# A two-layer attention kernel: other-half g, h and q copied raw in one ScalarE activation, q stacked later by GpSimd, opening reordered

## The diff under test

The loads bring block 4 of x before the weights for u, and both first blocks are projected and stacked before the product of those weights. The warm-up products are four instead of two. For a block of the other half the weight matrix now gives g, h, q, k in this order (two more 32-column parts are loaded), so that ScalarE takes k's high part and then g, h and q together, unrounded, in one 96-row activation. The q of these blocks is stacked by GpSimd in three operations: block 4 after the third piece of xt is split, the others before steps 22, 70 and 134 of the main loop. VectorE's q remainder for these blocks is gone. The row tiles 20 to 31 of the opening each get one additional product of the same kind into their bank, overwritten by the real one. The products of u for the last block all stand before `turn_max(0)`, and the last two of four splits of u are done by VectorE alone (`take_u`). Weights and factor of block 0 move from the opening to steps 6 and 8. Two small ranges of slots and three letters of `SPLITS` change.

```diff
+WARM_FROM, ROW_WARM = 20, 1
+Q_STACKS = (22, 70, 134)
...
+plan("act", 6, "weights", 0)
+plan("dve", 8, "factor", 0)
...
+        raw = sb("raw", [STACK, OWN])
+        gh0 = raw[0:2 * D, :]
...
             load_x(ARRIVAL[0])
+            load_x(ARRIVAL[1])
             eng.dma_start(w_vn_sb[:, :, :], w_vn).then_inc(wu_in, 16)
...
+            def stack_q(unit):
+                cut, done = at(unit), 3 * (unit - NOWN)
+                q = raw[2 * D:STACK, at(unit - NOWN)]
+                eng.wait_ge(qk_hi, 2 * ARRIVAL.index(unit) + 2)
+                eng.tensor_copy(qs[2 * D:3 * D, cut], q).then_inc(q_stacked, 1)
+                eng.wait_ge(q_stacked, done + 1)
+                eng.tensor_tensor(qs[D:2 * D, cut], q, qs[2 * D:3 * D, cut].bitcast(F32), ALU.subtract)\
+                   .then_inc(q_stacked, 1)
+                eng.wait_ge(q_stacked, done + 2)
+                eng.tensor_copy(qs[0:D, cut], qs[2 * D:3 * D, cut].bitcast(F32)).then_inc(q_stacked, 1)
+                eng.wait_ge(q_stacked, done + 3)
...
+            eng.wait_ge(xt_ok, 3)
+            stack_q(NOWN)
             for i in range(3, XT_FIRST):
                 split_xt(i)
...
+                if t in Q_STACKS:
...
+                    stack_q(NOWN + 1 + Q_STACKS.index(t))
...
+                if NOWN <= unit < NBLK and (s, c) == (0, 0):
+                    eng.wait_ge(q_stacked, 3 * (unit - NOWN + 1))
...
+                for _ in range(ROW_WARM if WARM_FROM <= k < FIRST_ROWS else 0):
+                    eng.matmul(row_bank(k), qs[0:STACK, 0:P], keys[0:STACK, at(c)], start=True, stop=True)
...
-            for _ in range(2):
+            for _ in range(4):
                 eng.matmul(mx[:, 0, :], zeros[:, 0:P], zeros, start=True, stop=True)
             eng.wait_ge(wqk_in, 16)
             project_qk(0)
+            project_qk(1)
...
-                for s in range(SUB if i < NBLK - 1 else SUB // 2):
+                for s in range(SUB):
                     project_u(i, s)
...
             turn_max(0)
-            project_u(NBLK - 1, 2)
             for t in range(AHEAD):
                 scores(t)
-                if t == 1:
-                    project_u(NBLK - 1, 3)
...
-                if n >= NOWN:
-                    eng.activation(gh0[:, at(n - NOWN)], st[2 * D:4 * D, i % 2, :], ACT.Copy)
-                eng.activation(ks[0:k_rows, at(n)], st[0:k_rows, i % 2, :], ACT.Copy).then_inc(qk_hi, 1)
-                eng.activation(qs[0:D, at(n)], st[q_from:q_from + D, i % 2, :], ACT.Copy).then_inc(qk_hi, 1)
+                if n < NOWN:
+                    eng.activation(ks[0:2 * D, at(n)], st[0:2 * D, i % 2, :], ACT.Copy).then_inc(qk_hi, 1)
+                    eng.activation(qs[0:D, at(n)], st[2 * D:3 * D, i % 2, :], ACT.Copy).then_inc(qk_hi, 1)
+                else:
+                    eng.activation(ks[0:D, at(n)], st[3 * D:4 * D, i % 2, :], ACT.Copy).then_inc(qk_hi, 1)
+                    eng.activation(raw[:, at(n - NOWN)], st[0:STACK, i % 2, :], ACT.Copy).then_inc(qk_hi, 1)
...
             maximum(0)
-            split_u(2)
+            take_u(2)
+            take_u(3)
```

More of the change, by code:

```diff
@@ L57 @@
 EARLY = ((8, 0, 5, 3, 15, 29),
-         (8, 5, 6, 7, 6, 15),
+         (8, 5, 6, 7, 9, 15),
          (8, 6, 7, 7, 20, 22),
@@ L150 @@
         if p + 1 < NOWN:
-            a, b = (11, 27) if own else (7, 23)
+            a, b = (11, 27) if own else (7, 24)
             a = max(a, SKEW - 7) if unit == 0 else a
@@ L227 @@
 SPLITS = ("daacbccccccccccccccccadaccccccccccccccacaccaccabccbdbdccbcacccac"
-          "ccdbacacccccacccacccaccaacbbacccacaccccccccccbaaccacacccacaccccc"
-          "ccccacacacccacccacccccacacccacccacccccccacccacacccacbccdccacccad"
+          "cdcbacacccccacccacccaccaacbbacacccaccccccccccbaaccacacccacaccccc"
+          "ccacacacacccacccacccccacacccacccacccccccacccacacccacbccdccacccad"
           "cccaawaaaaaaaadacaadbccaaacdbabbaadacacabacaaaabaacdcaacaaaaaaaa")
@@ L255, in build @@
         u_st = sb("u_st", [P, KT, P], F32R)
-        gh0 = sb("gh0", [2 * D, OWN])
+        raw = sb("raw", [STACK, OWN])
+        gh0 = raw[0:2 * D, :]
         y = sb("y", [P, CT, QB])
@@ L272, in build @@
         fold = sb("fold", [P, 3 * D])
-        w_all_sb = sb("w_all_sb", [P, CT, 5 * D])
+        w_all_sb = sb("w_all_sb", [P, CT, 7 * D])
         w_fgh_sb = sb("w_fgh_sb", [P, CT, 3 * D])
@@ L334, in build @@
         qk_psum, qk_hi, qk_lo = sem("qk_psum"), sem("qk_hi"), sem("qk_lo")
-        q_copied, k_copied = sem("q_copied"), sem("k_copied")
+        q_copied, k_copied, q_stacked = sem("q_copied"), sem("k_copied"), sem("q_stacked")
         u_psum, u_hi, u_ok = sem("u_psum"), sem("u_hi"), sem("u_ok")
@@ L367, in x_of, with lows @@
             return x_own[:, :, at(n)] if n < NOWN else x_oth[:, :, at(n - NOWN)]
+        def lows(m):
+            return sum(2 if n < NOWN else 1 for n in ARRIVAL[:m])
         def fg_steps(m):
@@ L387, in _ @@
             load_x(ARRIVAL[0])
+            load_x(ARRIVAL[1])
             eng.dma_start(w_vn_sb[:, :, :], w_vn).then_inc(wu_in, 16)
             eng.dma_start(w_fgh_sb[:, :, :], w_fgh).then_inc(wu_in, 16)
-            for i in range(1, NBLK):
+            for i in range(2, NBLK):
                 load_x(ARRIVAL[i])
@@ L423, in copy_qk @@
             def copy_qk(i):
-                cut = at(ARRIVAL[i])
-                eng.wait_ge(qk_hi, 2 * i + 2)
-                if ARRIVAL[i] >= NOWN:
+                n, cut = ARRIVAL[i], at(ARRIVAL[i])
+                if n >= NOWN:
+                    eng.wait_ge(qk_hi, 2 * i + 1)
                     eng.tensor_copy(ks[D:2 * D, cut], ks[0:D, cut].bitcast(F32)).then_inc(k_copied, 1)
-                    eng.wait_ge(k_copied, sum(n >= NOWN for n in ARRIVAL[:i + 1]))
-                eng.tensor_copy(qs[2 * D:3 * D, cut], qs[0:D, cut].bitcast(F32)).then_inc(q_copied, 1)
-                eng.wait_ge(q_copied, i + 1)
+                    eng.wait_ge(k_copied, n - NOWN + 1)
+                else:
+                    eng.wait_ge(qk_hi, 2 * i + 2)
+                    eng.tensor_copy(qs[2 * D:3 * D, cut], qs[0:D, cut].bitcast(F32)).then_inc(q_copied, 1)
+                    eng.wait_ge(q_copied, n + 1)
+            def stack_q(unit):
[9 more added lines that the diff above has]
+                eng.wait_ge(q_stacked, done + 3)
             for i in range(NBLK):
@@ L444, in _ @@
                     split_xt(XT_FIRST + t // XT_PIECE)
+                if t in Q_STACKS:
+                    eng.wait_ge(xt_ok, min(XT_FIRST + t // XT_PIECE + 1, KT // XT_PIECE))
+                    if "pool" in LO[:t]:
+                        eng.wait_ge(lo_ok["pool"], nth(LO, "pool", t - 1))
+                    stack_q(NOWN + 1 + Q_STACKS.index(t))
                 if t == 24:
@@ L478, in project_qk @@
                 n = ARRIVAL[i]
-                cols = slice(0, 3 * D) if n < NOWN else slice(D, 5 * D)
+                cols = slice(0, 3 * D) if n < NOWN else slice(3 * D, 7 * D)
                 rows = cols.stop - cols.start
@@ L482, in project_qk @@
                 if i >= 2:
-                    eng.wait_ge(qk_lo, 2 * (i - 1))
+                    eng.wait_ge(qk_lo, lows(i - 1))
+                    eng.wait_ge(qk_hi, 2 * (i - 1))
                 for k in range(CT):
@@ L720, in _ @@
             mm.then_inc(wu_psum, 1)
-            project_qk(1)
             k = 0
             for i in range(NBLK):
[L725 to L728, removed]
+                eng.wait_ge(qk_lo, lows(i + 1))
+                if ARRIVAL[i] < NOWN:
+                    eng.wait_ge(q_copied, ARRIVAL[i] + 1)
+                else:
+                    eng.wait_ge(k_copied, ARRIVAL[i] - NOWN + 1)
                 if i + 2 < NBLK:
@@ L780, in stack_hi @@
                 eng.wait_ge(qk_psum, i + 1)
-                q_from, k_rows = (2 * D, 2 * D) if n < NOWN else (D, D)
-                if n >= NOWN:
-                    eng.activation(gh0[:, at(n - NOWN)], st[2 * D:4 * D, i % 2, :], ACT.Copy)
-                eng.activation(ks[0:k_rows, at(n)], st[0:k_rows, i % 2, :], ACT.Copy).then_inc(qk_hi, 1)
-                eng.activation(qs[0:D, at(n)], st[q_from:q_from + D, i % 2, :], ACT.Copy).then_inc(qk_hi, 1)
+                if n < NOWN:
+                    eng.activation(ks[0:2 * D, at(n)], st[0:2 * D, i % 2, :], ACT.Copy).then_inc(qk_hi, 1)
+                    eng.activation(qs[0:D, at(n)], st[2 * D:3 * D, i % 2, :], ACT.Copy).then_inc(qk_hi, 1)
+                else:
+                    eng.activation(ks[0:D, at(n)], st[3 * D:4 * D, i % 2, :], ACT.Copy).then_inc(qk_hi, 1)
+                    eng.activation(raw[:, at(n - NOWN)], st[0:STACK, i % 2, :], ACT.Copy).then_inc(qk_hi, 1)
             def split_u(m):
@@ L886, in _ @@
             stack_hi(0)
+            stack_hi(1)
             eng.wait_ge(wu_psum, 1)
             eng.activation(w_u[:, :, :], acc_own[:, 0, 0:CT * 2 * D], ACT.Copy).then_inc(wu_ok, 1)
-            stack_hi(1)
             k = 0
@@ L898, in _ @@
                     split_u(i // 2 - 1)
```

(32 more changed lines are left out.)

## What the kernel has to compute

```python
# layer 0
q, k, v = Wq @ x, Wk @ x, Wv @ x              # 32, 32 and 256 rows
x1 = gamma0 * (v @ softmax(q.T @ k, -1).T) + x
# layer 1
f, g, h = Wf @ x1 + bf, Wg @ x1 + bg, Wh @ x1 + bh   # 32 rows each
x0 = h @ softmax(f.T @ g, -1).T
out = gamma1 * (Wv1 @ x0 + bv1) + x1
```

## Baseline

| | value |
|---|---|
| median of the runs | 633.63 us |
| the profiled execution | 634.26 us, span 632.5 us on the slowest core |
| TensorE (PE) busy | 595.6 us, 94% of the span |
| VectorE (DVE) busy | 446.0 us, 71% |
| ScalarE (ACT) busy | 479.0 us, 76% |
| GpSimd (POOL) busy | 416.9 us, 66% |
| chain that ended last | PE 74%, DVE 11%, ACT 10%, issue 3%, DMA 1% |
| mean granted TensorE clock | 0.962 to 0.973 by core |

### Its profile

The page is one execution under the profiler, slowest core; times in us unless marked ns, Lnnn a source line. Parts: engine busy times, 40 slices in busy tenths (PEclk is TensorE's granted clock), DMA queues, the critical chain, the costliest instruction groups (busy, mean ns, idle before and its releaser), DMA issues.

```text
span 632.5 us, 7853 instructions; the slowest of 8 cores (629.0 to 632.5 us)
## 1 busy us (share of the span) xinstructions
PE 595.6 (94%) x2546; PEld 401.6 (63%) x2546; DVE 446.0 (71%) x756; ACT 479.0 (76%) x1044; POOL 416.9 (66%) x343
## 2 busy tenths in 40 slices
PE   6999989999989999998999999999979999999896
PEld 3777667677767767775877777687746444444342
DVE  1895888887877778767788777478458747778332
ACT  1997889999889999879989978967658435445561
POOL 3266887985457868776778857675739357447593
PEclk9995999999999999999999999999999799999999
DMA  8910000000000000000000000000000000000001
GB/s 217 310 61 2 0 1 1 1 1 1 0 2 0 2 1 1 1 2 0 1 1 1 0 2 0 1 1 2 0 1 1 1 0 2 17 18 18 17 18 50
DMA packets 5032, 11.87 MB, mean 19 GB/s; under 512 B 800, under 2 KB 1152, under 8 KB 4480
## 3 DMA queue, kind: packets, MB, share of 16 engines
q1 hardware_dynamic: 4992, 11.37, 5.8%
HBM read 9.28 MB, written 2.10 MB: 18 GB/s over the span
## 4 chain that ended last, share of the span: by engine, by line
PE 74%; DVE 11%; ACT 10%; issue 3%; DMA 1%; SPq 0%; ACTq 0%
PE mx L517 12%; PE acc_own L565 8%; PE st L545 8%; PE acc_own L566 8%; PE acc_own L567 8%; PE acc L658 7%; DVE negmax L956 7%; PE acc L580 4%; PE acc L581 4%; ACT mx L798 3%; PE st L634 2%; PE acc_own L634 2%; PE aux L589 2%; ACT e_t L832 1%; DMA x_own<-in_x 1%
## 5 line engine op out<-in xcount | busy, mean ns | idle before, releaser
L455 POOL TENSOR_TENSOR p_lo<-e_t,p_hi 128x512 fp32r<-128x512 f32 x227 | 290.3, 1297 | 124.2 <-DVE p_hi L989 76.8
L956 DVE TENSOR_REDUCE negmax<-mx 128x1 f32<-128x512 f32 x368 | 247.5, 686 | 118.6 <-PE mx L517 117.0
L798 ACT ACTIVATE mx<-mx,negmax 128x512 f32<-128x512 f32 x240 | 160.3, 668 | 39.4 <-DVE negmax L956 36.5
L832 ACT ACTIVATE e_t<-st 128x512 f32<-128x512 f32 x256 | 153.9, 603 | 21.8 <-PE st L545 20.8
L517 PE MATMUL mx<-k_stack,q_stack 96*128 96x512 f32 x368 | 153.2, 434 | 13.8 <-ACT mx L798 9.8
L464 POOL TENSOR_TENSOR s<-e 128x512 f32<-128x512 f32 x64 | 81.8, 1313 | 51.9 <-PE acc L664 51.7
L989 DVE TENSOR_REDUCE p_hi<-e_t 128x512 fp32r<-128x512 f32 x159 | 107.3, 676 | 4.9 <-ACT e_t L832 4.9
L517 PEld LDWEIGHTS mx<-k_stack,q_stack 96*128 96x128 f32 x368 | 70.9, 193 | 61.1 <-ACT mx L798 27.0
L565 PE MATMUL acc_own<-p_hi,xt_hi 128*128 128x512 f32 x256 | 108.3, 423 | 1.0 <-DVE y L1012 1.0
L545 PE MATMUL st<-q_stack,k_stack 98*128 98x512 f32 x256 | 104.9, 411 | 3.3 <-ACT e_t L832 2.7
L566 PE MATMUL acc_own<-p_hi,xt_lo 128*128 128x512 f32 x256 | 102.1, 399 | 0.0
(11 more groups left out here) (128 smaller groups left out, 636.6 us busy)
## 6 DMA issues: line engine op xcount, KB each, us to landing
xt_raw<-in_xt SPq DMA_DIRECT2D x4, 1024.0 KB, 20.0
x_own<-in_x SPq DMA_DIRECT2D x4, 512.0 KB, 11.1
x_oth<-in_x SPq DMA_DIRECT2D x4, 512.0 KB, 11.8
out<-y SPq DMA_DIRECT2D x8, 256.0 KB, 2.5
w_vn_sb<-in_w_vn SPq DMA_DIRECT2D x1, 256.0 KB, 6.0
w_v_sb<-in_w_v SPq DMA_DIRECT2D x1, 256.0 KB, 16.9
w_all_sb<-in_w_all SPq DMA_DIRECT2D x1, 160.0 KB, 3.3
w_fgh_sb<-in_w_fgh SPq DMA_DIRECT2D x1, 96.0 KB, 8.0
```

What stands on the lines that cost most here:

```text
L455: eng.tensor_tensor(p_lo[:, t % RING, :], e_t[:, t % RING, :], p_hi[:, t % RING, :].bitcast(F32), ALU.subtract).then_inc(lo_ok["pool"], 1)
L798: eng.activation(row_bank(k), row_bank(k), ACT.Exp, bias=negmax[:, kind, s, c:c + 1], accum_out=lpart[:, kind, s, c:c + 1]).then_inc(rowsu ...
L832: eng.activation(e_t[:, t % RING, :], st[:, t % 2, :], ACT.Exp).then_inc(exp_ok, 1)
L956: eng.tensor_reduce(negmax[:, maxima_of(unit), s, c:c + 1], row_bank(k), AX.X, ALU.max, negate=True)\
```

## Timing with the edit

New time over old: 1.0023, so close to no change.

The changed kernel took 636.5 us, the middle of 19 executions. The kernel before, executed beside it, took 635.1 us, the middle of 13; its 633.63 us is the middle of three. The ratio is 1.0023, with a 95% interval of 1.0012 to 1.0034: slower by about a quarter of a per cent, where a gain of 4.5 us was forecast. The profiled execution took 635.05 us.

What follows compares the result with a forecast made beforehand. The change was taken to act on the first 60 us or so, where TensorE and ScalarE are nearly balanced and wait in turn. 1 + 1 + 4 - 1.5 = 4.5 us gained gave 629 us, 8 in 10 within 624.5 to 633.5 us.

Steps and rivals of the forecast that it cites:

- Start: At the kernel's start, doubled warm-up products and earlier x load speed the first projection (3.70 us, about half enough): 1 us gained.
- Steady opening: In the opening's steady blocks, ScalarE loses four raw copies, VectorE four subtractions; TensorE is full, so about 1 of 2.4 us arrives.
- Clock and late products: From 42 to about 65 us, doubled row products hold TensorE's clock up and late u products move away: 4 us gained.
- the three terms of the opening: The gains forecast for the first 60 us or so: start 1 us, steady opening 1 us, clock 4 us.
- Stacks of q: GpSimd's three added operations per other-half block, up to 2.5 us a stack, partly hidden by the ring: 1.5 us given back.
- Nothing else is given back: Across the whole kernel, the sum 1 + 1 + 4 - 1.5 subtracts only GpSimd's stacks, 1.5 us, and no other cost.
- The rival: Clock drops later, at first attention tiles, and stacks stall p_lo: 639 us at worst, about 636.5 part hidden; chance of slower 0.12.

## Looking back

### Why the prediction was wrong

The forecast was 629 us (624.5 to 633.5), 4.5 us below the kernel before. Measured were 636.5 us and a ratio of 1.0023 to the kernel before, which took 635.1 us beside it.

**The main cause** is work that the change moved in the main loop, not the new opening. With block 0's weights and factor put back into the opening the kernel took 634.75 us; with the row slots and the string of splits put back too it took 632.8 us, a ratio of 0.9970 (0.9951 to 0.9988) to the kernel before, against 1.0023 with them. The span averaged over all cores and executions went from 632.3 to 630.2 to 627.6 us. So these accompanying edits cost 3.7 us of the median and 4.7 us a core, and the rest of the change gains 2.7 us a core (630.3 us before).

Step by step:

- *Start, 1 us by more warm-up products and an earlier load:* held. The first row sum starts at 16.0 us on the middle core, against 17.4 and 16.8 us in two traces of before. The first projection took 1.88 us on every core, where it had taken 1.9 to 3.7 us. It does not start earlier: the longer warm-up keeps TensorE busy until about 8.2 us on core 5, and three cores of the kernel before had begun it by 6 us.
- *Steady opening, TensorE is full and only about 1 us of the 2.4 us taken from ScalarE arrives:* held, with 0.6 us. From the first to the 25th row sum 26.3 us became 25.7 us, and the chain of waits there is TensorE's alone.
- *Clock and late products, 4 us:* right mechanism, too large. The low clock of the opening shrank from 17 to 20 us to 6.8 us (10.2 us on one core), and without the doubled row products it was long again on six of eight cores, 638.8 us in all. But from the 25th row sum to the ninth exponential only about 2.3 us came (1.1 us in the last row sums, 0.7 us to the first exponential, about 0.5 us after it). All in all the ninth exponential came 3.4 to 4.1 us earlier, where the three terms of the opening make 6 us. The clock still fell, at 52 us, when the first attention tiles ran. On the clock the Trainium skill, page "TensorE: Matmul & The Clock Gate", section "What's actually happening", says that "the default state is throttled, and activity releases the throttle", with two levels. The traces agree: the rows show only 0.50 and 1.00 and mixtures of them, and the low level follows lulls (0.78 us busy of 2 us at 48 to 50 us).
- *Stacks of q, 1.5 us given back:* too high. With the three late stacks one column wide, one stretch shortened by 0.5 us and the others not at all. About 2.5 us of GpSimd work stayed hidden twice; that the ring of six p_lo tiles did it is likely, but no run changed the ring.
- *Nothing else is given back:* this is the step that failed. The sum had no term for the weights and factor of block 0 (four small exponentials of ScalarE, three small operations of VectorE), moved to steps 6 and 8 of the main loop, nor for the slots of row tiles and the splits. In the opening the four exponentials (0.86 us) cost nothing: putting them back left the ninth exponential at 64.8 us against 64.7 us. At step 6 they sit in a loop in which VectorE's maximum, ScalarE's row sum and TensorE's next row product wait for each other; the chain of waits runs through 0.76 us of them and through 0.49 us of the factor, and eight exponentials that had taken 21.6 us took 22.8 us on all cores. One more slot for the row tiles (7 to 24 instead of 7 to 23) moved the maximum, weights, factor and transposes of the other half's blocks one step later; with the other range of slots and the splits it came to 1.0 us at full clock. Which of these three small edits carries it was not separated.
- *Beyond the full-clock cost* (1.2 and 1.0 us) the moved work brought more low clock: 34.0 us a core against 27.2 us with all of it put back. In the stretch from the 73rd exponential a low clock near 188 us adds 1.2 us (14.1 against 12.9 us); it stood there on 26 of 40 cores in the traces with the new slots and on 6 of 24 in those with the old. One trace of each shows roughly where the cost lies: from the ninth exponential to layer 1 the mean of the cores was 417.3 us with the edits and 413.5 us without, in layer 1 149.6 and 148.9 us.
- *The rival, a clock that drops later, when the first attention tiles need TensorE, and stacks that stall p_lo, 636.5 us:* its time was met, by luck. The clock did drop later, at 52 us, but for 6.8 us only, and the opening still gained. The stacks cost 0.5 us and not several.
- *Layer 1 and the end* show no clear cost of the change: the kernel before spent 147.7 us there on the middle core in one trace and 150.6 us in another, the changed one 150.3 us. The means of the eight cores are 148.5, 149.6 and 149.6 us.

### What to carry to other kernels

Price every moved instruction where it lands, not only where it leaves: 1.4 us of small operations that cost nothing in the opening cost 1.2 us in a loop of engines that wait for each other in turn. When a change comes with small "harmless" edits of slots, time it without them; here they turned a gain of 0.3% into a loss of 0.2%. Comparing the lengths of equal stretches on all cores finds such costs to 0.1 us, where the total moves by more than that from one execution to the next.

### What the runs showed of the hardware

- The same 3.4 us of low clock cost 1.2 us or nothing, by place. In the kernel before, the stretch of eight exponentials from the 65th took 17.2 us on the seven cores with low clock in it (it began at 184 to 188 us) and 17.2 us on the one without. In the changed kernel the low clock began at 187 to 189 us on most cores, in the next stretch, and that took 14.1 us with it and 12.9 us without.
- Low clock that was saved came back as far less than half its time. The changed kernel with weights, slots and splits put back had 12.8 us less low clock a core than before (27.2 against 40.0 us), and the mean core gained 2.7 us, with 0.5 us paid to a stack of q.
- Unchanged code showed different low stretches from one trace to the next: core 3 of the kernel before had low clock for 3.4 us at 188 us in one trace and for 6.8 us at 185 us in the other, and its middle core differed by 2.9 us in layer 1 (147.7 and 150.6 us).
- About 2.5 us of GpSimd work in the middle of its stream delayed nothing twice, in a kernel with its tiles in a ring of six, and cost 0.5 us once.
